# Depthwise 5x5 convolution on TensorE: images stored in pairs, column by column, in the moving operand

## What was changed

The tiles of the moving operand, `xh` and `xl`, held image by image 34 columns (32 and a zero on each side). Now image g and image 16+g share a row of 34 columns x 2, the two images' values of one column next to each other. A shifted window of a matmul's moving operand is 8 runs of 64 elements where it was 16 runs of 32. ScalarE and VectorE write (and VectorE reads back) these tiles with a step of two elements. The product in PSUM has the same interleaved order, so each of the two result instructions of a step becomes two of half the size, which read PSUM with a step of two elements.

```diff
-        xh = [sb(f"b_xh{i}", [P, IMAGES, WP + 2], F32R) for i in range(SLOTS)]
-        xl = [sb(f"b_xl{i}", [P, IMAGES, WP + 2], F32R) for i in range(SLOTS)]
+        xh = [sb(f"b_xh{i}", [P, IMAGES // SIDE, WP + 2, SIDE], F32R) for i in range(SLOTS)]
+        xl = [sb(f"b_xl{i}", [P, IMAGES // SIDE, WP + 2, SIDE], F32R) for i in range(SLOTS)]
...
-            return view(raw[tile][:, :], c * WH, [[2 * C8 * WH, IMAGES], [C8 * WH, 2], [1, WH]])
+            return view(raw[tile][:, :], c * WH, [[2 * C8 * WH * IMAGES // SIDE, SIDE], [2 * C8 * WH, IMAGES // SIDE],
+                                                  [C8 * WH, 2], [1, WH]])
 
         def own(t):
-            return t[:, :, 1:WP + 1].rearrange("p b (h w) -> p b h w", h=2)
+            return t[:, :, 1:WP + 1, :].rearrange("p g (h w) s -> p s g h w", h=2)
...
-                    at = lambda t: view(raw[t][:, :], h * IMAGES * C8 * WH + c * WH, [[C8 * WH, IMAGES], [1, WH]])
-                    src = ps[:, p, h, :].rearrange("p (b w) -> p b w", w=WH)
-                    if tile[0] == "v":
-                        dve.tensor_scalar(at(tile), src, own, None, ALU.add).then_inc(done, 1)
-                    else:
-                        dve.scalar_tensor_tensor(at(tile), src, own, at(f"v{j // STEPS}"), ALU.add, ALU.add).then_inc(done, 1)
+                    at = lambda t, s: view(raw[t][:, :], (s * IMAGES + h * IMAGES // 2) // SIDE * 2 * C8 * WH + c * WH,
+                                           [[C8 * WH, IMAGES // SIDE], [1, WH]])
+                    src = lambda s: view(ps[:, p, h, :], s, [[WH * SIDE, IMAGES // SIDE], [SIDE, WH]])
+                    for s in range(SIDE):
+                        if tile[0] == "v":
+                            m = dve.tensor_scalar(at(tile, s), src(s), own, None, ALU.add)
+                        else:
+                            m = dve.scalar_tensor_tensor(at(tile, s), src(s), own, at(f"v{j // STEPS}", s), ALU.add, ALU.add)
+                    m.then_inc(done, 1)
...
-                            some, cols = slice(h * IMAGES // 2, (h + 1) * IMAGES // 2), slice(1 - d, 1 + WP - d)
+                            some = slice(h * IMAGES // 2 // SIDE, (h + 1) * IMAGES // 2 // SIDE)
+                            runs = lambda t: t[:, some, 1 - d:1 + WP - d, :].rearrange("p g w s -> p g (w s)")
                             last = matmul3(pe, ps[:, p, h, :], th[p][:, wt], tl[p][:, wt],
-                                           xh[p][:, some, cols], xl[p][:, some, cols], start=d == 0, stop=d == 1)
+                                           runs(xh[p]), runs(xl[p]), start=d == 0, stop=d == 1)
```

More of the change, by code:

```diff
@@ L596, in depthwise_phase @@
     RING = 8
+    SIDE = 2
     with ExitStack() as ctx:
@@ L694, in _ @@
                 for w in (0, WP + 1):
-                    pool.memset(t[:, :, w:w + 1].bitcast(F32), 0.0).then_inc(cleared, 1)
+                    pool.memset(t[:, :, w:w + 1, :].bitcast(F32), 0.0).then_inc(cleared, 1)
             def load(n, r):
```

## The program it belongs to

```python
def conv2d(x, w, b, pad, groups=1): ...          # NCHW, float32
qk = conv2d(x, w_qk, b_qk, pad=0)
q, k = jnp.split(qk, 2, axis=1)
v = conv2d(x, w_v, b_v, pad=0)
cape = conv2d(v, w_cape, b_cape, pad=2, groups=DIM)     # 5x5 depthwise
q = im2cswin(conv2d(q, w_q5, b_q5, pad=2, groups=DIM) + cape)
k = im2cswin(conv2d(k, w_k5, b_k5, pad=2, groups=DIM) + cape)
...                                                     # attention, then a 55x55 depthwise layer
```

## The kernel as it stood

| what | value |
| --- | --- |
| time, median of 3 | 13321.97 us |
| the profiled execution's own time | 13313.61 us |
| its span | 13311.9 us |
| mean granted TensorE clock | 0.994 of full speed |
| first and last start of a b_ matmul | 1581.0 and 4121.8 us |
| matmuls of the b_ stage | 3 x 3456, all of 512 columns |
| PE busy over the span | 98% |
| DVE, ACT busy over the span | 84%, 62% |

### One profiled run, no edit

The page is one execution under the profiler, slowest core; times in us unless marked ns, Lnnn a source line. Parts: engine busy times, 40 slices in busy tenths (PEclk is TensorE's granted clock), DMA queues, the critical chain, the costliest instruction groups (busy, mean ns, idle before and its releaser), DMA issues. The chain is left out here.

```text
span 13311.9 us, 232541 instructions
## 1 busy us (share of the span) xinstructions
PE 13073.4 (98%) x75912; PEld 11002.0 (83%) x75912; DVE 11188.8 (84%) x14394; ACT 8262.6 (62%) x10982; POOL 4846.0 (36%) x4383
## 2 busy tenths in 40 slices
PE   8999899999998999999999999899999999999999
PEld 7999877777776777777777777699999999999999
DVE  7777577777776888888888888699999999999999
ACT  6888644444445777777777777555555555555555
POOL 1000122222223666666666666433233333323332
PEclk9999999999999999999999999899999999999999
DMA  7999888888885555555555555445445444544443
GB/s 220 282 282 280 260 284 281 283 284 287 278 282 176 137 141 144 144 142 134 138 136 140 144 144 142 131 111 130 128 112 130 129 114 127 130 128 113 130 129 88
DMA packets 1791298, 2327.47 MB, mean 175 GB/s; under 512 B 44032, under 2 KB 1546880, under 8 KB 1741056
## 3 DMA queue, kind: packets, MB, share of 16 engines
q1 hardware_dynamic: 1704960, 1839.90, 45.2%
q0 software_dynamic: 86016, 484.84, 16.4%
HBM read 1507.15 MB, written 817.40 MB: 175 GB/s over the span
## 5 line engine op out<-in xcount | busy, mean ns | idle before, releaser
L77 PE MATMUL e_ps<-e_xh,e_th 128*128 128x480 f32 (+7 forms) x8640 | 2946.3, 341 | 19.3 <-DVE e_xl L1563 19.3
L79 PE MATMUL e_ps<-e_xh,e_tl 128*128 128x480 f32 (+7 forms) x8640 | 2954.9, 342 | 0.0
L78 PE MATMUL e_ps<-e_xl,e_th 128*128 128x480 f32 (+7 forms) x8640 | 2948.0, 341 | 0.0
L1156 DVE TENSOR_REDUCE c_nmax<-c_ps_s 128x2 f32<-128x512 f32 x2048 | 1405.2, 686 | 760.5 <-PE c_ps_s L1011 708.8
L1116 ACT ACTIVATE c_prob<-c_ps_s,c_nmax 128x256 f32<-128x256 f32 x4096 | 1714.2, 471 | 411.5 <-DVE c_nmax L1156 377.4
L1504 POOL TENSOR_TENSOR e_g<-e_t 128x3777 f32<-128x3777 f32 x192 | 1246.0, 6490 | 1460.8 <-DVE e_xl L1563 1404.2
L77 PEld LDWEIGHTS e_ps<-e_xh,e_th 128*128 128x128 f32 x8640 | 1621.5, 188 | 104.0 <-DVE e_xl L1563 19.9
L78 PEld LDWEIGHTS e_ps<-e_xl,e_th 128*128 128x128 f32 x8640 | 1623.7, 188 | 86.6
L79 PEld LDWEIGHTS e_ps<-e_xh,e_tl 128*128 128x128 f32 x8640 | 1622.1, 188 | 80.6
L1534 ACT ACTIVATE e_th<-e_g 128x1920 fp32r<-128x1920 f32 x384 | 1582.4, 4121 | 3.0
L1569 DVE TENSOR_TENSOR e_tl<-e_g,e_th 128x1920 fp32r<-128x1920 f32 x384 | 1524.1, 3969 | 7.6 <-ACT e_th L1534 3.8
(11 more groups left out here) (156 smaller groups left out, 27564.1 us busy)
## 6 DMA issues: line engine op xcount, KB each, us to landing
e_t<-kpad POOLq DMA_DIRECT2D x384, 944.8 KB, 10.5
b_t<-in_w POOLq DMA_DIRECT2D x1152, 96.0 KB, 6.0
q<-a_tok SPq DMA_DIRECT2D x32, 3072.0 KB, 17.6
k<-a_tok SPq DMA_DIRECT2D x64, 1536.0 KB, 9.9
v<-a_tok SPq DMA_DIRECT2D x32, 3072.0 KB, 18.2
b_raw_v<-v SPq DMA_DIRECT2D x24, 4096.0 KB, 30.1
b_raw_q<-q SPq DMA_DIRECT2D x24, 4096.0 KB, 18.3
b_raw_k<-k SPq DMA_DIRECT2D x24, 4096.0 KB, 32.2
```

The lines of the kernel that those rows point to most:

```text
L77: pe.matmul(out, w_hi, x_hi, start=start, stop=False)
L78: pe.matmul(out, w_hi, x_lo, start=False, stop=False)
L79: return pe.matmul(out, w_lo, x_hi, start=False, stop=stop)
L1156: dve.tensor_reduce(nmax[:, h, :], ps_s[:, h % 2, :].rearrange("p (b t) -> p b t", b=2), AX.X, ALU.max, negate=True).then_inc(maxed, 1)
```

## Timing with the edit

Run time stayed within half a per cent, down by 0.24%.

The kernel after takes 13290.94 us (median of 16 runs, 13277.33 to 13297.73), the kernel before 13322.1 us beside it (16 runs, 13316.78 to 13328.16). The ratio is 0.9976, 95% interval 0.9968 to 0.9984: 31 us faster, where 72 had been forecast.

What follows compares the result with a forecast made beforehand. The prediction took TensorE to bound the changed stage (busy 496.70 of 500 us): 78 us off the path, less a few us for steps that miss VectorE's slack, gave 13250 us, range 13215 to 13350.

Steps and rivals of the forecast that it cites:

- TensorE would save 7.5 ns a matmul, 78 us: Long-path matmuls of the b_ stage: each falls to about 0.2375 us, 7.5 ns less over 10368 matmuls, 78 us.
- each break between runs costs about 1 ns: Moving operand's reads on TensorE: 14 ns over a contiguous operand put down to 15 breaks, near 1 ns each.
- half the breaks, half the cost: Moving operand's reads on TensorE: 8 runs leave 7 breaks of 15, so a matmul costs about 0.2375 us.
- VectorE would need 3.7 to 3.9 us a step and fit: VectorE in the b_ stage: four half-size results bring its work to 3.7 to 3.9 us in a 4.27 us step.
- The rival that forecast half its rate, and about 13550 us: VectorE's results: two-element step makes each 0.75 us, about 4.8 us a step; slower by over 0.2% given 0.20.
- I take off a few us for steps that miss it: Steps of the b_ stage: a few us of the gain lost where VectorE misses its slack of about 0.3 us.
- the slack in a step at 0.3 us: VectorE between a step's end and the low parts due one step later: only about 0.3 us to spare.
- DMA, busy at a share of 0.88, has room for a shorter stage: DMA during the b_ stage: at a share of 0.88 it has room for a stage 3% shorter.

## Looking back

### Why the prediction was half right

**TensorE would save 7.5 ns a matmul, 78 us: right in size, by a wrong rule.** The mean distance between the starts of neighbouring matmuls fell from 243.5 to 236.3 ns, 74 us over the stage, and with TensorE's reads changed alone, everything else as before, it was 236.3 ns too. But the reason given, that each break between runs costs about 1 ns, is not what happens. The six matmuls of the shift d = 0, whose runs of 64 elements start 8 bytes past a multiple of 16, average 245 ns, no better than before; the twelve others average about 232, nearly as little as the 231 of the 512-column matmuls of the long convolution, whose operand is contiguous. When the order of the shifts was changed, the slow six went along with d = 0. The mean of the two kinds happens to lie where "half the breaks, half the cost" put it, so the good size was luck. The Trainium skill ("SBUF — State Buffer", section "SBUF: two separate sides") speaks of 16-byte lines in SBUF and of a penalty for an access that crosses into a new one; the 245 and 232 ns of the kernel after go with it. The kernel before, with 16 runs, shows 242 to 245 ns at every shift, so these runs don't make a full rule for shorter runs.

**VectorE would need 3.7 to 3.9 us a step and fit: it fits, and needs a little less.** Its work is 2016 us of 2450, with 18 matmuls of 2450/10150 us to a step, so 3.6 us a step. The four shorter result instructions, which read PSUM with a step of two elements, take 0.25 us more than the two did (1.66 against 1.41 us); writing and reading the operand with such a step costs VectorE nothing that can be seen (1222 against 1218 ns). The rival that forecast half its rate, and about 13550 us, fell with that. With the new storage but TensorE's old pattern of reads the kernel lost only 15 us (ratio 1.0013), through the turns of the loop.

**"I take off a few us for steps that miss it": this term was mis-sized.** It should have been some 38 us of the stage, and it doesn't come from steps of the ordinary kind, which all fit. The prediction put the slack in a step at 0.3 us; VectorE stands idle for 0.68 us ahead of the results of a step. Once in 48 steps VectorE's loop branches backward, and VectorE then stands until code has been fetched. That pause, from the branch to the first instruction of the next pass, was 3.02 us on the mean and became 5.14. A pause of 3 us already uses up what a step has to spare, so the growth passes straight to TensorE: its ten waits went from 15.2 to 38.0 us in sum, +23 us. And behind seven of these ten waits (3.1 to 4.5 us between neighbouring starts, against 1.3 to 1.8 before) TensorE's granted clock falls to its lower level (1.2 GHz) for 3.4 or 6.8 us, behind none before; the matmuls there start 0.43 us apart, which is nearly all of the other 15 us. 74.4 - 22.9 - 14.7 = 37 us, the measured shortening of the stage.

**Why the pause grew.** The main cause of the missing half is the fetch of the loop's code waiting behind data. A load of 4096 KB is in flight when the branch comes, and the first code packet starts only as the load's traffic ends, 2.6 to 4.0 us after the branch (1.0 to 1.5 before). VectorE's next instruction follows the start of that packet by 1.8 to 2.0 us in either kernel. Halving that one load (half of its tile then keeps old values, so this shows a cause and is no kernel to use) brought the pause to 2.85 us, the waits to 15.5 us and the stretches at the lower clock to none, and with them the whole gain: the stage took 72 us less than before, the kernel 73 us less (13253.85 against 13326.85 us, ratio 0.9946). Two things had worsened the meeting. The change shortens the steps between the order for the load and the branch, so that the branch comes 15.6 us after the order and not 16.6; with TensorE's part alone and VectorE's program untouched the pause was already 4.20 us. And VectorE's longer body (514 instructions for 418) puts the crossing into a new piece of code 4 to 5 us ahead of the branch, so that one more packet is asked for in the traffic; empty instructions that brought this about in the kernel before, with its body as long as it was, made its pause 3.89 us and cost it 12 us (ratio 1.001, 1.0 to 1.0019), and ones that undid it in the kernel after brought its pause to 4.16 us. The Trainium skill ("Runtime: NRT & Kernel Launch", section "Instruction fetch mechanics") says that a taken branch out of the window of fetched code forces a fetch by DMA before execution goes on; the trace agrees, with a code packet 1.0 to 4.0 us behind each of these branches and no instruction of the next pass ahead of it. It has the code come in blocks of 16 KiB; the packets recorded here are of 8192 bytes and come about every 128 instructions. Why a packet shortly ahead of the branch delays the next one is not shown by these runs, only that it does, by 0.9 to 1.0 us a turn, and that with the load halved the pause is 2.85 us in spite of it.

The step that failed is then the term of "a few us": it allowed for ordinary steps that miss their slack and left out the ten turns of the loop, which cost 38 us more than before. With it falls the claim that DMA, busy at a share of 0.88, has room for a shorter stage: the loads had it, but the fetch of code in their way did not. The trace of before had a hint of it, in VectorE's ten spells of idle time "issue" and in TensorE's ten waits for L738, at the same ten places (waits, 1700 to 4000 us; in all us, times, the longest):

```profile
DVE b_tl L735 <- issue: 19.1, 10, 2.2
PE b_ps L77 <- DVE b_xl L738: 11.1, 10, 1.4
```

### What to carry to other kernels

When a stage gets faster, look at what it meets at its rare points, not only at its steady step: a backward branch of a busy engine needs its code fetched, and if a large load is timed to be in flight there, the pause is paid by all and may cost the clock as well. What may help, and was not tried here, is to give the loads that surround a loop's turn another time, or to unroll so that the turn falls into a quiet stretch. For a moving operand in SBUF, let the runs start on 16 bytes, the shifted ones too; in pairs of float32 only every second shift does. How much of the gain over 16 runs is due to longer runs and how much to where they start, these runs don't tell.

### What the runs showed of the hardware that was not expected

- A matmul of 512 columns: about 232 ns with 8 runs of 64 float32 values that start on 16 bytes, 245 ns with 8 runs that start 8 bytes past it, 242 to 245 ns with 16 runs of 32, 231 ns with one contiguous run.
- VectorE's pause behind a backward branch: 2.85 us (mean) in quiet, 3.02 to 5.27 us with a load of 4096 KB ending about the same time, up to 6.38 us in a single turn.
- Waits of TensorE between full steps (start to start) of 2.1 to 5.0 us were often, not always, followed by 3.4 or 6.8 us at half the clock: 7 of 10 in the kernel after, with one of 3.6 us that was not. Of those of 1.3 to 2.0 us, in any run, none was.
- Writing fp32r with a step of two elements, and reading x in the order that goes with it, cost ScalarE 13% (1055 to 1187 ns for 1024 elements) and VectorE nothing (1218 to 1222).
